# The second attention in fp32 with heads 32 rows apart, and its batches interleaved with the first attention

## The diff under test

- Queries and keys stay fp32. A head's 8 values are padded to 32 columns, so that four heads fill 128 columns; one turn on TensorE puts four heads 32 rows apart. A product takes 32 rows, and four heads follow one another on the four row groups, each into a bank of its own (`round2`). The bf16 causal mask is still added by a product.
- The splitting into parts is gone. ACT copies the turned queries to SBUF, VectorE the turned keys, times the gains.
- Norms, projection and head norms go batch by batch: batch 0's within the first attention's batches 2 and 3, the others' within the second attention. The inverse root is ACT's Ln and Exp and one Newton step on VectorE, in place of Sqrt, a reciprocal and table loads.
- `PAIRS` lists which of four 1024-wide parts of PSUM each unit of work uses, in order, and which engine reads it.
- The first attention's last two output products now stand between rounds of the second attention.
- The gate is computed in two halves (batches 0 and 1, then 2 and 3), the first within the second attention; its exponential is a power on GpSimd.

```diff
+PAIRS = (
+    (("p", 0), 2, "act"), (("q", 0), 0, "act"), (("k", 0), 1, "dve"),
+    (("s", 0, 0, 0), 0, "act"), (("s", 0, 0, 1), 1, "act"), (("p", 1), 2, "act"),
+    (("s", 0, 1, 0), 0, "act"), (("s", 0, 1, 1), 1, "act"), (("s", 0, 2, 0), 2, "act"), (("s", 0, 2, 1), 0, "act"),
+    (("q", 1), 1, "act"), (("k", 1), 2, "dve"),
...
+        qkn = sb("qkn", [P, 2, T, H, 32])
+        operands = [qt[:, 1 + i].rearrange("p m i -> p (m i)").rearrange("p (w j i) -> p w j i", w=2, j=4) for i in range(2)]
...
-            def group_roots(i):
-                n = GROUPS[i][1]
-                act.wait_ge(s["s64_ready"], i + 1)
-                nc_.activation(r64[:, 0:n], v64[:, 0:n], ACT.Sqrt).then_inc(s["r64_ready"], 1)
-                nc_.preload_act_table(ACT.Exp)
...
+            def qkv_read(b):
+                act.wait_ge(s["qkv_done"], b + 1)
+                group = halves(pair_of(("p", b)), T)
+                if b == 0:
+                    act.wait_ge(s["v2_cleared"], 1)
+                nc_.copy(v2[b][:, :, :, 0:HD], group[:, :, 2 * D:3 * D].rearrange("p t (h d) -> p t h d", d=HD))
+                if b > 1:
+                    act.wait_ge(s["qkn_ready"], b - 1)
+                nc_.copy(qk_raw[:, b % 2], group[:, :, 0:2 * D])
+                if b:
+                    act.wait_ge(s["s64_ready"], b)
+                nc_.activation(sq2, group[:, :, 0:2 * D], ACT.Square).then_inc(s["pair_act"], 1)
+            def head_roots(b):
+                act.wait_ge(s["s64_ready"], b + 1)
+                nc_.activation(l64[:], v64[:], ACT.Ln).then_inc(s["ln_done"], 1)
+                act.wait_ge(s["ln_done"], b + 1)
+                if b:
+                    act.wait_ge(s["qkn_ready"], b)
+                nc_.activation(r64[:], l64[:], ACT.Exp, scale=-0.5).then_inc(s["r64_ready"], 1)
...
+                if b == 3:
+                    head_roots(0)
...
+                if b == 2:
+                    qkv_read(0)
+            def queries2_out(b):
+                act.wait_ge(s["ops_turned"], 2 * b + 1)
+                nc_.copy(operands[b % 2][:, 0], halves(pair_of(("q", b)), 4)).then_inc(s["pair_act"], 1)
+            queries2_out(0)
+            def chunk2(b, n, i):
+                act.wait_ge(s["qk2_chunk"], 6 * b + 2 * n + i + 1)
+                if b:
+                    act.wait_ge(s["pv2_done"], 2 * b if n else 2 * b - 1)
+                nc_.activation(pb[2 * (0, 2, 1)[n] + i], pair_of(("s", b, n, i)), ACT.Exp, bias=shift2[:, 3:4]).then_inc(s["pair_act"], 1)
...
+            for b in range(B):
+                chunk2(b, 0, 0)
+                chunk2(b, 0, 1)
+                if b < B - 1:
+                    qkv_read(b + 1)
+                chunk2(b, 1, 0)
+                if b < B - 1:
+                    head_roots(b + 1)
+                if b:
+                    turned(b - 1)
+                chunk2(b, 1, 1)
...
-            def group_normalised(i):
-                first, n, _ = GROUPS[i]
-                dve.wait_ge(s["r64_ready"], i + 1)
-                v.reciprocal(i64[:, 0:n], r64[:, 0:n]).then_inc(s["p3_dve"], 1)
-                dve.wait_ge(s["p3_dve"], 2 * i + 2)
...
+            def head_norms(b):
+                dve.wait_ge(s["r64_ready"], b + 1)
+                v.scalar_tensor_tensor(n64[:, 0], v64[:], -0.5, r64[:], ALU.mult, ALU.mult).then_inc(s["newton"], 1)
+                dve.wait_ge(s["newton"], 3 * b + 1)
+                v.tensor_tensor(n64[:, 1], n64[:, 0], r64[:], ALU.mult).then_inc(s["newton"], 1)
+                dve.wait_ge(s["newton"], 3 * b + 2)
+                v.scalar_tensor_tensor(i64[:], n64[:, 1], 1.5, r64[:], ALU.add, ALU.mult).then_inc(s["newton"], 1)
+                dve.wait_ge(s["newton"], 3 * b + 3)
+                if b:
+                    dve.wait_ge(s["ops_turned"], 2 * b)
+                else:
+                    dve.wait_ge(s["operands_zeroed"], 1)
                 for w in range(2):
-                    last = v.tensor_tensor(qkn[:, w, first:first + n].rearrange("p t (h d) -> p t h d", d=HD),
-                                           raw_of(qk_raw, i)[:, :, D * w:D * (w + 1)].rearrange("p t (h d) -> p t h d", d=HD),
-                                           i64[:, 0:n, H * w:H * (w + 1), None].to_broadcast([P, n, H, HD]), ALU.mult)
+                    last = v.tensor_tensor(qkn[:, w, :, :, 0:HD], qk_raw[:, b % 2, :, D * w:D * (w + 1)].rearrange("p t (h d) -> p t h d", d=HD),
+                                           i64[:, :, H * w:H * (w + 1), None].to_broadcast([P, T, H, HD]), ALU.mult)
                 last.then_inc(s["qkn_ready"], 1)
-                dve.wait_ge(s["qkn_ready"], i + 1)
+            def keys2_out(b):
+                dve.wait_ge(s["ops_turned"], 2 * b + 2)
+                v.tensor_scalar(operands[b % 2][:, 1], halves(pair_of(("k", b)), 4), gain2[:, 0:1], None, ALU.mult).then_inc(s["pair_dve"], 1)
...
-            def split(b):
-                q, k = (tiles(qkn[:, w], b).rearrange("p t (h d) -> p (t h) d", d=HD) for w in range(2))
-                kg, pq, pk = rest[:, 0], parts[:, 0], parts[:, 1]
-                n = [0]
...
-                k_scaled = part(v.tensor_tensor(kg, k, gain2[:, None, :].to_broadcast([P, T * H, HD]), ALU.mult))
-                q1 = part(v.tensor_copy(pq[:, :, 0:3], times(q, 3)))
...
+            head_sums(0)
+            stats_y(1)
+            weigh(3, 2)
+            scaled_y(1)
+            weigh(3, 3)
+            x2_sums(1)
+            weigh(3, 4)
+            head_norms(0)
+            weigh(3, 5)
+            x2_scaled(1)
+            keys2_out(0)
...
+            stats_y(2)
+            head_sums(1)
+            head_norms(1)
+            scaled_y(2)
+            x2_sums(2)
+            keys2_out(1)
+            x2_scaled(2)
+            x2_gain(2)
...
+            gate_logits(0)
+            gate_exponents(0)
+            add_attention(2)
+            gate_weights(0)
...
+            def turn_operand(b, w):
+                pe.wait_ge(s["qkn_ready"], b + 1)
+                unit = ("qk"[w], b)
+                pair_free(unit)
+                if b == 0:
+                    pe.wait_ge(s["exp_done"], 6 * B - 1 + w)
+                for j in range(4):
+                    for t in range(T):
+                        at = S * j + P * t
+                        last = turn(pair_of(unit)[:, at:at + P], qkn[:, w, t, 4 * j:4 * (j + 1)].rearrange("p h d -> p (h d)"), ident[:])
+                last.then_inc(s["ops_turned"], 1)
...
+            def round2(b, n):
+                if n == 0:
+                    pe.wait_ge(s["pair_act"], PAIR["q", b][2])
+                    pe.wait_ge(s["pair_dve"], PAIR["k", b][2])
+                units = ("s", b, n, 0), ("s", b, n, 1)
+                for unit in units:
+                    pair_free(unit)
+                bank = [pair_of(units[r // 2])[:, 512 * (r % 2):512 * (r % 2 + 1)] for r in range(4)]
+                q, k = operands[b % 2][:, 0], operands[b % 2][:, 1]
+                heads = range(4) if n == 1 else range(n, n + 2)
+                first, wide = (P, P) if n == 1 else (0, S)
+                for i, j in enumerate(heads):
+                    for r in range(4):
+                        rows_ = slice(32 * r, 32 * (r + 1))
+                        mm(bank[r][:, wide * i:wide * (i + 1)], k[rows_, j, first:first + P], q[rows_, j, first:S],
+                           start=(i == 0), stop=False, skip_group_check=True)
+                for r in range(4):
+                    last = mm(halves(bank[r], len(heads))[:, :, 0:P], ident_bf[:], later_bf[:, None, :].to_broadcast([P, len(heads), P]),
+                              start=False, stop=True, skip_group_check=True)
+                    if r % 2:
+                        last.then_inc(s["qk2_chunk"], 1)
...
-                    if k < 2:
-                        lhs, rhs = kT2[:, e, m, 0:P], qT2[:, m]
-                    else:
-                        lhs, rhs = kT2[:, e, m, P:S], qT2[:, m, P:S]
...
+            scores(3, 2)
+            scores(3, 3)
+            scores(3, 4)
+            pe.wait_ge(s["pair_act"], PAIR["p", 0][2])
+            values(3, 0)
+            scores(3, 5)
+            sums(3, 0)
+            turn_operand(0, 0)
+            turn_operand(0, 1)
+            values(3, 1)
+            turn_x2(1)
+            pe.wait_ge(s["operands_zeroed"], 1)
+            round2(0, 0)
+            sums(3, 1)
+            project2(1)
+            round2(0, 1)
+            pe.wait_ge(s["hT2_ready"], 2)
+            pe.wait_ge(s["y_norm"], 2)
+            out_product(2)
+            round2(0, 2)
+            values2(0, 0)
+            turn_operand(1, 0)
+            turn_operand(1, 1)
+            values2(0, 1)
+            round2(1, 0)
+            turn_x2(2)
+            turn_outputs(0)
+            pe.wait_ge(s["hT2_ready"], 3)
+            out_product(3)
+            project2(2)
...
+            layer(7, W_L3, [h2b[:, 0], h2b[:, 1]])
             down(0)
-            pe.wait_ge(s["x3_done"], B)
```

(215 more changed lines are left out.)

470 lines of the change are left out of this document (142 added, 328 removed), and 9 rows, old and new, of the table PAIRS.

## The program it belongs to

```python
B, T, C = x.shape                    # 4, 256, 128
h = _rms(x, n1_w)
q = _rms(heads(wq), qn_w)            # 16 heads of 8
k = _rms(heads(wk), kn_w)
v = heads(wv)
scores = jnp.einsum('bhqd,bhkd->bhqk', q, k) * HD ** (-0.5)
attn = jax.nn.softmax(jnp.where(causal[None, None], scores, -jnp.inf), axis=-1)
ao = jnp.einsum('bhqk,bhkd->bhqd', attn, v)...reshape(B, T, C) @ wo.T
x = x + ao                           # its first 32 columns set to zero
xf = _rms(x, n2_w).reshape(-1, C)
probs = jax.nn.softmax(xf @ gate_w.T, axis=-1)     # 4 experts, the top 2 kept
moe = wts[:, 0:1] * o0 + wts[:, 1:2] * o1 + wts[:, 2:3] * o2 + wts[:, 3:4] * o3
return x + moe
```

## Baseline

| what | before |
|---|---|
| time, median of 3 runs | 283.25 us (281.79 to 285.01) |
| span of the profiled execution | 284.9 us |
| busy: TensorE | 225.1 us (79%), 1906 instructions |
| busy: weight loads (beside TensorE) | 155.4 us (55%) |
| busy: VectorE | 160.6 us (56%) |
| busy: ScalarE | 128.9 us (45%) |
| busy: GpSimd | 74.2 us (26%) |
| chain that ended last: TensorE / VectorE / ScalarE / GpSimd | 55% / 24% / 10% / 4% |

### Profiler output for the unedited kernel

One profiled execution on the slowest core, in us unless ns is written; L12 is line 12 of the kernel. 1 busy time (PEld: TensorE's weight loads), 2 busy tenths in 40 slices (PEclk: granted clock), 3 DMA queues, 4 the chain that ended last, 5 costly groups with the idle time before them and its releaser, 6 DMA issues.

```text
span 284.9 us, 4858 instructions
## 1 busy us (share of the span) xinstructions
PE 225.1 (79%) x1906; PEld 155.4 (55%) x1906; DVE 160.6 (56%) x335; ACT 128.9 (45%) x175; POOL 74.2 (26%) x77
## 2 busy tenths in 40 slices
PE   0386985798789989968916897698985996999993
PEld 0253544434345546533805584466663896898983
DVE  1988798271843664561494878938515134853313
ACT  0225895863724434420430537956576250424240
POOL 3518599800006054057006121000003003000000
PEclk9999999999999999995985699979999798699999
DMA  7800270000060240330060000000000000000000
GB/s 197 374 1 0 56 244 5 1 2 0 21 147 2 62 107 2 97 68 2 20 145 3 0 0 2 0 2 0 1 2 0 2 0 0 1 21 18 0 18 18
DMA packets 10067, 11.73 MB, mean 41 GB/s; under 512 B 928, under 2 KB 9648, under 8 KB 9792
## 3 DMA queue, kind: packets, MB, share of 16 engines
q1 hardware_dynamic: 10048, 11.47, 14.1%
HBM read 10.38 MB, written 1.09 MB: 40 GB/s over the span
## 4 chain that ended last, share of the span: by engine, by line
PE 55%; DVE 24%; ACT 10%; POOL 4%; issue 3%; DMA 2%; POOLq 0%; DVEq 0%; SPq 0%; ACTq 0%
PE banks L1516 13%; PE banks L1272 8%; PE banks L1239 5%; DVE probs L888 5%; PE banks L1300 4%; PE banks L1421 3%; PE banks L1553 3%; PE banks L1167 3%; PE banks L1371 2%; ACT probs L546 2%; PE banks L1292 2%; DMA rows<-in_rows 2%; PE banks L1399 2%; PE banks L1322 2%; ACT probs L585 2%
## 5 line engine op out<-in xcount | busy, mean ns | idle before, releaser
L888 DVE TENSOR_TENSOR probs<-probs,eb 128x1024 f32<-128x1024 f32 x24 | 29.4, 1242 | 32.1 <-ACT probs L546 32.1
L585 ACT ACTIVATE probs<-banks,shift 128x1024 f32<-128x1024 f32 x24 | 26.5, 1116 | 25.9 <-PE banks L1403 25.9
L1272 PE MATMUL banks<-probs,kvt 128*64 128x512 f32 (+1 forms) x128 | 25.8, 537 | 8.5 <-DVE probs L888 8.3
L546 ACT ACTIVATE probs<-banks,key_shift 128x1024 f32<-128x1024 f32 x24 | 25.9, 1112 | 12.0 <-PE banks L1239 11.6
L1239 PE MATMUL banks<-qt,kT 64*128 64x512 f32 x96 | 25.3, 628 | 2.6 <-ACT probs L546 2.1
L360 POOL TENSOR_TENSOR qin<-qss,minus_half 128x16 f32<-128x16 f32 x8 | 23.1, 2902 | 6.3 <-DVE qss L727 6.2
L1516 PE MATMUL banks<-keys_space,wb 128*128 (+1 forms) x72 | 20.9, 445 | 0.0
L1272 PEld LDWEIGHTS banks<-probs,kvt 128*64 128x64 f32 x128 | 8.4, 147 | 22.7 <-DVE probs L888 12.2
L1371 PE MATMUL banks<-ident_bf,parts 128*128 128x128 bf16 x128 | 10.2, 244 | 10.3 <-DVE parts L961 7.9
L1399 PE MATMUL banks<-qt 128*128 128x128 bf16 (+1 forms) x128 | 16.4, 266 | 1.9 <-ACT probs L585 1.1
L1117 DVE SCALAR_TENSOR_TENSOR x<-banks,ga,x 128x96 f32 (+1 forms) x32 | 10.2, 318 | 12.9 <-PE banks L1553 8.9
(11 more groups left out here) (214 smaller groups left out, 443.4 us busy)
## 6 DMA issues: line engine op xcount, KB each, us to landing
spread<-softmax_inverse_sums SPq DMA_DIRECT2D x16, 256.0 KB, 5.6
eb<-bias_table SPq DMA_DIRECT2D x4, 512.0 KB, 6.0
wb<-in_wb SPq DMA_DIRECT2D x1, 1842.0 KB, 10.8
wa<-in_wa SPq DMA_DIRECT2D x1, 1160.0 KB, 7.3
x<-in_x SPq DMA_DIRECT2D x1, 512.0 KB, 4.3
softmax_inverse_sums<-zin SPq DMA_DIRECT2D x4, 128.0 KB, 1.7
out<-x SPq DMA_DIRECT2D x4, 128.0 KB, 1.8
rows<-in_rows SPq DMA_DIRECT2D x1, 456.0 KB, 5.9
```

The source lines that it names most:

```text
L546: nc_.activation(pb[c], sc[:, 1024 * (c % 2):1024 * (c % 2 + 1)], ACT.Exp, bias=key_shift[:, b, k:k + 1]).then_inc(s["exp_done"], 1)
L585: nc_.activation(pb[c], sc[:, 1024 * SLOT[c]:1024 * (SLOT[c] + 1)], ACT.Exp, bias=shift2[:, 3:4]).then_inc(s["exp2_done"], 1)
L888: v.tensor_tensor(p, p, w, ALU.mult).then_inc(s["mult_done"], 1)
L1272: last = mm(out, vn[:, b, part], rhs, start=(part == 0), stop=(part == 2))
```

## A guess before measuring

It took a serial chain of waits, with no engine full, as the bound. 283.25 less 22.8 (head), plus 1.4 (batch 0's projection), plus 2 (turns, VectorE), plus 2 (stalls), less 3 (gate, clock): about 263 us, range 252 to 275.

## On the chip

The kernel now needs 5.0% less time.

| | before | after |
|---|---|---|
| time, median of 4 runs | 284.1 us | 270.3 us (268.9 to 270.7) |
| ratio to before | 1 | 0.950 (95% interval 0.944 to 0.956) |
| span of the profiled execution | 284.9 us | 268.9 us |
| first value products of the first attention | 60.32 us | 61.65 us |
| first score products of the second attention | 155.69 us | 145.14 us |

So the three stretches took 95.4, 67.5 and 61.8 us before, and 83.5, 67.2 and 56.5 us after: 11.9 us went ahead of the second attention, 0.2 us within it, 5.2 us behind it.

The account below looks back on a forecast made before the run.

Parts of the forecast that it names:

- The serial head: From the last first-stage projection to the second attention's first products, 139.74 to 162.58 us: removing it saves 22.8 us.
- Two us for the new turns and VectorE's extra work: Between the first attention's multiplies: batch 0's turns and VectorE's extra work add 2 us.
- two for stalls on the first attention's last outputs: TensorE's order now waits for the third and fourth batches' first-stage outputs: adds 2 us.
- Four 32-row products run side by side: Second attention's score products: four cost about what two 64-row products do now, 1.05 us a chunk.
- The strongest way to the other side: 32-row fp32 products run one after another: 12 rounds each cost 2.6 us more, about 294 us; slower by over 1%: 0.09.
- The four batches' stretch stays as it is: Second attention, 162.58 to 219.86 us: its 57.3 us for four batches are kept.
- Three us for the early gate and the clock: Gate taken early and a clock that need not recover: saves 3 us.

## Review

### Why the prediction was right, and which of its steps were wrong

The kernel became faster, 284.1 to 270.3 us (ratio 0.950, 0.944 to 0.956), for two reasons, and a third part of the change brought nothing:

- **A shorter preparation of the second attention.** Queries and keys are no longer split into bf16 parts, batch 0 is prepared alone, and one copy on ACT and one on VectorE take the place of six on VectorE. With batch 0's preparation put back behind the first attention the kernel still took 270.9 us, and from the end of the projection to the first score products it was 9.8 us, against 16.0 before. The splitting alone, left out of the kernel before, gave 5.9 us (280.1 against 286.0) and 4.1 of those 6.2. A further 4.2 us were won ahead of the projection's end, and there VectorE's order stands out: in the kernel before TensorE waited 3.92 us for the first attention's last VectorE product, which stood behind the norms of two batches, and then ran at a granted clock of 0.53; with batch 0 late that wait is 0.94 us. This and the rest of the 6.2 were read from the traces only, not tried by themselves.
- **The first half of the gate within the second attention.** Put back ahead of the experts, it cost 6.0 us (276.3 us), of which about 1 is a wait that the new order of VectorE's work made; another order, with a longer such wait, cost 3.2 more. TensorE's two waits at the gate (1.23 and 0.84 us) are the smaller part: behind them the granted clock was 0.50 for 5 us, where the kernel after has 1.00.
- **The early preparation of batch 0 brought nothing as it stands.** It is worth 9.3 us (262.3 against 271.6, of which some 1.4 is TensorE's clock in the projection) if GpSimd's multiplication of 128x2048 is cut into four instructions, and nothing if it is not (270.3 against 270.9). In the kernel after, VectorE's instructions with two SBUF inputs meet that multiplication in three places on TensorE's way, two of them by the early placing, and wait for its end: 4.76, 5.07 and 3.72 us for work of 0.4 to 0.8 us, and TensorE waits 7.9 us for them. Cutting it gave 8.0 us.

The Trainium skill states the rule (SBUF — State Buffer, Summary: rules for kernel authors): when a VectorE instruction with two SBUF inputs and a GpSimd instruction that reads SBUF meet, the second to issue blocks until the first has ended. This trace agrees: VectorE's instructions end 0.27 or 0.28 us behind GpSimd's.

Step by step:

- *The serial head between the last projection and the second attention's first score products, taken as 22.8 us, goes away.* This step failed. The row taken for the first products (162.58 us in the chain of waits) was the fourth chunk; the first began at 155.69, so the head was 16.0 us. The chain lists only what released the next step, and had left the first three chunks out; the 12.1 us of TensorE's work in the head, read as turns and copies, held their products too. And the early placing, by which the head was to go, won nothing: what it gained was lost to VectorE's waits. The head is shorter by the lighter preparation instead. Ahead of the second attention 11.9 us were won.
- *Two us for the new turns and VectorE's extra work, two for stalls on the first attention's last outputs.* Mis-sized: the products of those outputs started without a wait, but TensorE waited 7.9 us for VectorE, and 8.0 us came back when GpSimd's instruction was cut. The cause, GpSimd, was not among the terms.
- *Four 32-row products run side by side at about 1.05 us a chunk.* Right in kind, and better in size: 0.58 us a chunk. The 1.05 us were read from the first attention's products; the second attention's own, in bf16, had taken 0.68 us (16.3 us over 24 chunks). The strongest way to the other side, one after another and about 294 us, fell with it.
- *The four batches' stretch stays as it is (57.3 us, counted from the fourth chunk).* The length held: from the first score products to the first expert layer it was 67.5 us before and 67.2 after. The work did not stay: the splitting went out, and batch 1's preparation, two output products of the first attention and the gate's first half came in. That these would cancel was not worked out; here the number was right by luck.
- *Three us for the early gate and the clock.* Right in kind, too small: 5.2 us in the traces of before and after, 6.0 us when the gate was put back.

So 263 us was 7 us under the measured 270.3 and the range, 252 to 275, held it. The terms erred in both directions: too long a head, too small a price for VectorE's waits, too little for the gate. With the head at its 16.0 us the same sum would have given 270 us, and that too would have been partly luck, since the early placing, which was to pay for it, gave nothing.

### What to carry to other kernels

Work that is moved beside another stage meets what the other engines do there: before a VectorE instruction with two SBUF inputs is placed, look at what GpSimd does at that time; a long GpSimd instruction cut into four cost GpSimd at most 2 us (4.55 to between 5.2 and 6.5) and gave this kernel 8.0. The first row of a line in the chain of waits need not be its first execution: take the start of a stage from the engine's own timeline. And price a short wait of TensorE with the clock that the rows behind it show, not with its length alone.

### What the runs showed of the hardware that was not expected

GpSimd waits in the same way: its multiplication that started 0.29 us behind a VectorE product of two SBUF inputs (106.27 us, 1.23 us long) took 5.34 us in place of the 4.55 of one that met none. The hold is by instruction: with four pieces VectorE came in between them, and its instructions of 4.76 and 5.07 us took 1.49 and 1.84.

What a wait of TensorE costs by the clock can be over the wait itself. With the first half of the gate put back ahead of the experts TensorE waited for 1.23 and 0.84 us, and then the granted clock was 0.50 for 5 us and 0.91 for 8: by these shares an estimated 2.5 and 0.7 us lost, for 2.1 us of waits. In the kernel after TensorE stood for 4.3 us from 132 us on, and the clock was 0.55 behind it, in windows of that profile (stretch, length, busy us of TensorE, its weight loads, VectorE, ScalarE and GpSimd, granted clock, DMA share, GB/s):

```profile
132.00:136.40 4.40, 0.11 (x12) 0.02 (x3) 4.40 (x2) 0.00 (x0) 4.07 (x1) 1.00 0.00 0
136.40:140.00 3.60, 3.59 (x18) 3.27 (x20) 1.59 (x3) 0.00 (x0) 0.00 (x0) 0.55 0.02 5
```

The sixteen turns of queries and keys there took 3.38 us, and 1.97 us with GpSimd's multiplication in four pieces, where TensorE had waited 1.06 us ahead of them.
